# 32-head attention: scores by two 64-row halves of the array instead of block-diagonal queries over 128 rows

### Which function is being tuned?

```python
q = x @ Wq.T
k_raw = context @ Wk.T
v_raw = context @ Wv.T
...
q = _rmsnorm(q)
k = _rmsnorm(k)
scale = HEAD_DIM ** (-0.5)          # HEAD_DIM = 8, NHEADS = 32
scores = jnp.einsum('bhnd,bhmd->bhnm', q, k) * scale
attn = jax.nn.softmax(scores, axis=-1)
out = jnp.einsum('bhnm,bhmd->bhnd', attn, v)
```

### What does the change do?

The scores of a group are computed by two matmuls for each stripe, one over rows 0 to 63 with heads 0 and 1 (200 query columns), one over rows 64 to 127 with heads 2 and 3 (200 columns). The two halves write different PSUM banks, and the banks of a pair now hold (heads 0 and 1 of both groups) and (heads 2 and 3 of both groups). The values read the exponentials from the new places. Nothing else is changed; `qbd` is still built with its zeros.

```diff
@@ -586,8 +586,11 @@
             wait(pe, exp_done, 4 * n + r - 1)
             for g in (2 * r, 2 * r + 1):
                 for rows in stripes(MSZ[t]):
-                    last = nc.tensor.matmul(k.psum[rows, SC + 2 * (r % 2) + g % 2, 0:4 * S], kt[:, n % 2, g, rows],
-                                            qbd[:, b, g, :, :].rearrange("p h n -> p (h n)"), start=True, stop=True)
+                    for pair in range(2):
+                        dims, heads = slice(64 * pair, 64 * pair + 64), slice(2 * pair, 2 * pair + 2)
+                        last = nc.tensor.matmul(k.psum[rows, SC + 2 * (r % 2) + pair, g % 2 * 2 * S:(g % 2 + 1) * 2 * S],
+                                                kt[dims, n % 2, g, rows], qbd[dims, b, g, heads, :].rearrange("p h n -> p (h n)"),
+                                                start=True, stop=True)
             last.then_inc(s_done, 1)
 
         def values(n, r):
@@ -602,7 +605,7 @@
                 for h in range(4):
                     last = nc.tensor.matmul(
                         k.psum[32 * h:32 * h + 32, PV + g // 4, (g % 4) * S:(g % 4 + 1) * S],
-                        vs[0:MSZ[t], n % VS, 4 * g + h, :], pr[0:MSZ[t], n % 2, r, g % 2, h * S:(h + 1) * S],
+                        vs[0:MSZ[t], n % VS, 4 * g + h, :], pr[0:MSZ[t], n % 2, r, h // 2, (2 * (g % 2) + h % 2) * S:(2 * (g % 2) + h % 2 + 1) * S],
                         start=(t == 0 and g % 4 == 0), stop=(t == MT - 1), skip_group_check=True)
```

### Where does the old version spend its time?

How to read it: one execution, slowest core, us unless ns; L and a number is a source line. 1 busy time by engine, 2 the same in 40 slices (tenths; PEclk the granted TensorE clock), 3 DMA queues, 4 the chain that set the end, 5 groups by cost and what they waited for, 6 DMA issues and landing times.

```text
span 636.6 us, 16063 instructions; the slowest of 8 cores (629.5 to 636.6 us)
## 1 busy us (share of the span) xinstructions
PE 597.7 (94%) x6721; PEld 464.2 (73%) x6721; DVE 432.4 (68%) x1039; ACT 332.3 (52%) x707; POOL 101.5 (16%) x132
## 2 busy tenths in 40 slices
PE   5899999999999999999899999999999999999995
PEld 3557777788996899454577786555778789998595
DVE  5799887656436455797878886986888855435315
ACT  3667876783223223676666664756666633224310
POOL 4264441110320034000000000000000003750000
PEclk9899999999999999999999999999999999999887
DMA  8930000000569235200000000000000001558000
GB/s 239 295 106 4 4 5 4 4 5 1 152 206 325 72 100 193 105 2 1 0 1 2 1 1 1 2 1 0 1 2 2 1 2 56 193 183 227 15 1 13
DMA packets 17330, 40.24 MB, mean 63 GB/s; under 512 B 1922, under 2 KB 12038, under 8 KB 17002
## 3 DMA queue, kind: packets, MB, share of 16 engines
q1 hardware_dynamic: 17258, 39.22, 19.3%
HBM read 39.01 MB, written 0.20 MB: 62 GB/s over the span
## 4 chain that ended last, share of the span: by engine, by line
PE 71%; ACT 13%; DVE 11%; issue 3%; DMA 1%; POOL 0%; DVEq 0%; ACTq 0%; POOLq 0%
PE psum L936 11%; ACT g_pr L1821 7%; PE psum L1658 7%; PE psum L1719 6%; PE psum L943 6%; PE psum L603 5%; PE psum L589 5%; PE psum L559 4%; PE psum L1743 4%; PE psum L1729 3%; PE psum L1313 2%; PE psum L1334 2%; PE psum L1677 2%; DVE g_mx L1912 2%; PE psum L1756 2%
## 5 line engine op out<-in xcount | busy, mean ns | idle before, releaser
L1001 POOL TENSOR_TENSOR m_h<-m_hu,m_WB 128x200 f32<-128x200 f32 x56 | 37.0, 665 | 395.1 <-ACT m_WB L989 351.6
L672 ACT ACTIVATE a_pr<-psum 128x800 f32<-128x800 f32 (+1 forms) x96 | 77.2, 834 | 18.9 <-PE psum L589 17.0
L936 PE MATMUL psum<-XT,W 128*128 128x200 f32 x448 | 84.9, 335 | 0.1
L1719 PE MATMUL psum<-g_KT,g_QT 128*100 128x512 f16 (+1 forms) x288 | 67.9, 369 | 8.9 <-ACT g_pr L1821 8.2
L936 PEld LDWEIGHTS psum<-XT,W 128*128 128x128 f32 x448 | 75.4, 190 | 0.6 <-DMA W<-in_L_W 0.5
L1832 ACT ACTIVATE g_pt<-psum 128x500 f16<-128x500 f32 (+1 forms) x96 | 44.5, 500 | 49.3 <-PE psum L1729 49.3
L1658 PE MATMUL psum<-g_Wkv,ctx_parts 128*128 128x512 f16 (+1 forms) x288 | 68.4, 379 | 0.0
L1924 DVE TENSOR_TENSOR g_pt<-psum,g_pt 128x500 f16<-128x500 f32 (+1 forms) x96 | 51.5, 566 | 22.9 <-ACT g_pt L1832 22.9
L1821 ACT ACTIVATE g_pr<-psum,g_nb,g_pos 100x512 f32<-100x512 f32 x64 | 60.5, 957 | 11.4 <-DVE g_nb L1917 11.4
L1719 PEld LDWEIGHTS psum<-g_KT,g_QT 128*100 128x100 f16 x288 | 32.8, 124 | 36.9 <-ACT g_pr L1821 18.8
L1051 DVE SCALAR_TENSOR_TENSOR m_a<-m_th,psum 128x200 f32<-128x200 f32 x56 | 20.2, 361 | 55.5 <-ACT m_th L976 55.4
(11 more groups left out here) (276 smaller groups left out, 996.2 us busy)
## 6 DMA issues: line engine op xcount, KB each, us to landing
W<-in_L_W SPq DMA_DIRECT2D x28, 768.0 KB, 5.1
c_values<-in_ctx SPq DMA_DIRECT2D x4, 1280.0 KB
h_ctxT<-in_ctxT SPq DMA_DIRECT2D x2, 1444.0 KB, 12.2
g_Wq<-in_L_Wq SPq DMA_DIRECT2D x1, 2048.0 KB, 17.6
g_Wo<-in_L_Wo SPq DMA_DIRECT2D x1, 2048.0 KB, 23.1
c_values<-in_ctx SPq DMA_DIRECT2D x8, 82.0 KB
h_Wkv<-in_L_WkvT SPq DMA_DIRECT2D x1, 512.0 KB, 10.9
g_raw<-in_L_Wk SPq DMA_DIRECT2D x1, 512.0 KB, 7.9
```

Of the source, the lines that this page charges most:

```text
L672: nc.scalar.activation(pr[0:m, n % 2, r, :, :], k.psum[0:m, bank:bank + 2, 0:4 * S], ACT.Exp).then_inc(exp_done, 1)
L936: last = nc.tensor.matmul(k.psum[:, at + c % BUF, 0:T], weights.gate_up(first + c, n, w), k.XT[:, w, :], start=(w == 0), stop=(w == DC - 1))
L1719: last = nc.tensor.matmul(k.psum[0:S, SC + g, 0:n], QT[:, q, h, :], KT[:, key, h // GRP, g * BANK:g * BANK + n], start=(j == 0), stop=(j = ...
```

### How long did it take before?

| | before |
|---|---|
| time, median of 3 runs | 636.82 us (636.56 to 636.89) |
| the profiled execution's own time | 638.64 us |
| its span (slowest core) | 636.6 us |
| PE busy | 597.7 us (94%) |
| DVE busy | 432.4 us (68%) |
| ACT busy | 332.3 us (52%) |
| score matmuls L589 | 736, mean 334 ns |
| value matmuls L603 | 1536, mean 250 ns |
| exponentials L672 | 96, mean 834 ns |

### Faster or slower?

Run time went up by 2.2%.

| | before | after |
|---|---|---|
| time, median | 636.86 us (636.56 to 637.26) | 650.21 us (650.13 to 651.46) |
| ratio, 95% interval | | 1.0216 (1.0201 to 1.0231) |
| first to last value matmul, mean of cores 0, 1, 4, 5, 6 | 108.5 us | 121.5 us |
| idle time of TensorE listed in that stretch, mean of the same cores | 2.6 us | 8.8 us |
| matmuls of TensorE | 6721 | 7457 |

Idle time is listed where a gap is longer than 0.15 us. The loop of the first attention is 12.9 us longer on the mean of those cores, whose span grew by 14.9 us (630.8 to 645.7 us): most of the loss lies in the loop, and 1.8 us lie behind it, where these cores' granted clock reads 0.99 to 1.00 after the change and 1.00 before. The 13.4 us between the medians are no exact measure of the same thing, since the slowest cores of the profiled execution before were two others, 636.1 and 636.6 us at a granted clock of 0.981.

What follows compares the result with a forecast made beforehand. TensorE was taken to bound the loop; two shape changes a round cost 0.30 us against 0.17 us saved, 0.13 us times 96 rounds, 12 us more, giving 649 us, with a range of 628 to 661 us.

Steps and rivals of the forecast that it cites:

- TensorE bounds the loop: Loop of the kernel before: TensorE is busy 9.99 of 10 us at full clock, VectorE 8.86, ScalarE 8.16.
- The two row halves run side by side: Score matmuls of each round: if the halves run together, 0.34 us becomes about 0.17, 16 us over 96 rounds.
- Issue should allow nearly this, as 32 transposes run at 14 ns each: TensorE's doubled score matmuls: 32 transposes take 0.45 us, 14 ns each, against the 10.6 ns needed.
- Each change of shape costs 0.15 us: Between 128-row and 64-row tiles in each round: an estimated 0.15 us per change, from 0.13 and 0.21 us seen elsewhere.
- Two changes a round against 0.17 us saved: 0.13 us times 96, 12 us: Each round on TensorE's path: 0.30 us paid, 0.17 saved, so 12 us more over 96 rounds, 649 us.
- The other side, 629 us with VectorE as the next limit: Loop: changing only rows costs nothing, VectorE and ScalarE limit the gain to some 8 us; chance of faster 0.35.

### Why the time was foreseen and most of its cause was not

The prediction said 649 us and 650.2 us was measured, but it had the loss from changes of tile shape, and most of it comes from something else. The main cause: the change raises TensorE's matmuls from 152 to 184 in a tile, and its program, which arrives in blocks of 126 or 127 matmuls with their weight loads, does not keep up. With all 128 rows and no change of shape, but the doubled matmuls kept, the kernel was as slow (ratio 1.0223, against 1.0216 for the change itself). With eight matmuls of 8 columns added to the old scores of each round, and no change of shape, it was again 1.0231 (1.0142 to 1.0320). With the transposes done in 24 fewer matmuls a tile, and one more change of shape, the changed kernel fell to 1.0080 (1.0038 to 1.0122). The gaps stand after the same counts of matmuls on all cores, inside groups that no semaphore divides, and after the change all 107 of them that stand inside such a group end 1.23 to 1.60 us after the end of a 16 KB packet of the instruction queue.

- *TensorE bounds the loop.* Right. It was busy for 49.1 of 50 us of the loop before, and what it lost there came out at the end.
- *The two row halves run side by side.* Right. The 16 score matmuls of a round all start within 0.12 us, where 16 of the same 200 columns over all 128 rows start over 0.29 us or more, and with the change of shape they cost 0.30 us in place of 0.34. Without the change of shape that would be an estimated 0.17, half of 0.34; no run measured it alone.
- *Issue should allow nearly this, as 32 transposes run at 14 ns each.* This step failed. A short burst says what TensorE can take from a program that is already there; how fast a long stretch of program arrives shows over many blocks. Three kernels with 184 matmuls in a tile all ran at about 1700 matmuls in 50 us, 29.4 ns each; from the gap at matmul 979 to matmul 2118 on core 0 it was 29.5 to 31.4 ns, while a gap-free tile of the changed kernel runs at 26 ns (184 in 4.81 us). At 29.4 ns a tile takes 184 x 29.4 ns = 5.4 us. The kernel before needs 152 matmuls in 4.66 us in a gap-free tile, 30.6 ns each: it already ran at about that rate, and its trace had a few such gaps, 0.2 to 0.8 us long, that were not read.
- *Each change of shape costs 0.15 us.* Nearly right: 0.11 to 0.14 us in the chain. A single small 64-row matmul in each round of the old kernel made it 1.8% slower (ratio 1.0115 to 1.0249) with no gaps in its steady tiles.
- *Two changes a round against 0.17 us saved: 0.13 us times 96, 12 us.* The sum failed. In a gap-free tile the eight changes cost 1.02 us together; 0.68 us of columns are saved (the estimated 0.17 four times), and 0.18 us comes back because the pipeline ran empty at the start of a tile anyway (scores 0.52 us there before). That leaves 0.15 us a tile, at most 3.6 us in all, not 12.
- *The other side, 629 us with VectorE as the next limit.* It did not come; VectorE's busy share fell with the rest.

The account, mean of five cores: the loop grew by 12.9 us. Listed idle time grew by 6.2 us (2.6 to 8.8), and about nine more gaps hide 0.25 us each under a modelled end, 2.2 us. The 0.15 us a tile add up to 3.6 us. That is 12.0 of 12.9 us. The last term is an upper end: with the small 64-row matmuls a steady tile took 0.73 us more, 17.5 us for 24 of them, and the loop grew by 13.7 us only. For the run with all 128 rows in every score matmul, which has no such term: 10.5 us of listed idle time and 13.6 more gaps times 0.25 us make 13.9 of 14.0 us. The landing at 649 us was thus chance in the main: a term too large by 8 us or more stood where one of about 8 us was missing, and only the sign and a small part of the loss came from the cause that the sum named.

What stays open: why a block takes that long to arrive. The trace divides the time but does not explain it: after a gap the next packet starts 1.0 to 2.1 us later, a packet takes 0.9 to 1.5 us, and a gap ends 1.2 to 1.6 us behind it. Blocks of 126 or 127 matmuls followed each other in 3.0 to 4.5 us, median 3.8. No run changed any of the three parts. How fast the changed kernel would be with neither gaps nor changes of shape was not measured, as the reordering that should have halved the changes put another chain in front.

### What carries over to other kernels?

Count TensorE's instructions per microsecond of a long stretch before splitting matmuls into smaller tiles, and set it beside what the kernel reaches where it has gaps of no named cause: a split that saves columns can cost more in program than in array. Where several tile shapes are in one loop, count the changes and price each from the chain; the price can fall away where the pipeline runs empty anyway. Here, gaps inside a group of like instructions, at the same count of instructions on every core, were late program and not a wait; the packets of the instruction queue, set beside the gaps, can confirm it.

### What was not expected of the hardware?

- In this loop TensorE got its program at about 1700 matmuls with their weight loads in 50 us, 29.4 ns each (29.5 to 31.4 ns over the blocks behind the gap at matmul 979, core 0); kernels that wanted more stood still at the ends of blocks of 126 or 127 matmuls, for up to 2.2 us each time.
- One 16 KB packet came for each such block, and the next one started 1.0 us or more after the gap in front of a block had ended.
- Short bursts are far quicker: eight matmuls of 8 columns pass in 0.06 us.
- A change between 64-row and 128-row tiles of the same 32 columns costs 0.11 to 0.14 us, and the weight loads of the new shape start only with its first matmul (both at 65.59 us on core 5 after the change), where within one shape the load goes ahead (load at 69.11, matmul at 69.17 us).
